# Graph attention in split fp32: the probabilities divided and split before the blocks are moved between partitions

## What was changed

Each row chunk of the probabilities is divided by its sum on ScalarE (weights) before it is turned; the reciprocal is taken per chunk. The turned blocks are split into high and low parts where they lie, and the moves carry both parts, 16 DMAs of 128 KB, straight to where TensorE reads them. The rows of x and adj are permuted on the host for the transposed load and the mask, so that an output chunk consists of one quadrant of each chunk and the moved blocks need no rearranging. TensorE waits for all moves of a graph once, before the first attention product, where it waited for each chunk's low part. The layer norm's scaling on ScalarE (normalise) comes behind the last high part, where it stood between the second and third exponential. The output's multiply-add becomes an add. The last two graphs get the same treatment, with the moves of the last one shared by two queues as before.

```diff
-        q_t = split_pair("q_t")
+
+
+
+        def both_parts(name):
+            return sb(name, [P, 2 * C * D], F32R)
+
+        def parts(t):
+            return tuple(t[:, C * D * h:C * D * h + C * D].rearrange("p (c d) -> p c d", c=C) for h in range(2))
+
+        def in_blocks(t):
+            return t[:].rearrange("p (t h k i j) -> p t h k (i j)", t=S, h=2, i=R, k=R)
+
+        q_both = both_parts("q_both")
+        q_t = parts(q_both)
         v = [split_pair(f"v{k}") for k in range(2)]
-        p_t = split_pair("p_t")
+        p_both = both_parts("p_both")
+        p_t = in_blocks(p_both)
+
+        p_t_last = in_blocks(q_both)
...
-        blocks = sb("blocks", [P, S, R, R, Q])
-
-        p_raw = sb("p_raw", [P, S, R, R, Q])
+
+        blocks = sb("blocks", [P, S, 2, R, R, Q])
+        to_move = blocks[:].rearrange("p s h k i j -> p s h k (i j)")
+        blocks_r = blocks.bitcast(F32R)
...
-            def move_blocks(b, first=False, quadrants=range(S)):
-                sp.wait_ge(turned, STEPS * b + STEPS)
-                if not first:
-                    sp.wait_ge(pt_lo, STEPS * b)
+            def move_blocks(b, to=p_t, quadrants=range(S)):
+
+
+                sp.wait_ge(pt_lo, STEPS * b + STEPS)
                 for s in quadrants:
                     for t in range(S):
-                        sp.dma_start(p_raw[Q * s:Q * s + Q, t], blocks[Q * t:Q * t + Q, s]).then_inc(moved, 16)
+                        sp.dma_start(to[Q * s:Q * s + Q, t].bitcast(F32), to_move[Q * t:Q * t + Q, s]).then_inc(moved, 16)
...
-            def attend(b, par, half, p_pair, i):
-                (p_hi, p_lo), (v_hi_part, v_lo_part) = p_pair, v[par]
-                pe.wait_ge(pt_lo, STEPS * b + i + 1)
+            def attend(b, par, half, p_parts, i):
+                v_hi_part, v_lo_part = v[par]
                 for j in range(R):
-                    pe.matmul(half[i][:], p_hi[:, i, cols(j)], v_hi_part[:, j, :], start=(j == 0), stop=False)
-                    pe.matmul(half[i][:], p_hi[:, i, cols(j)], v_lo_part[:, j, :], start=False, stop=False)
-                    done = pe.matmul(half[i][:], p_lo[:, i, cols(j)], v_hi_part[:, j, :], start=False, stop=(j == R - 1))
+                    p_hi, p_lo = p_parts[:, i, 0, j, :], p_parts[:, i, 1, j, :]
+                    pe.matmul(half[i][:], p_hi, v_hi_part[:, j, :], start=(j == 0), stop=False)
+                    pe.matmul(half[i][:], p_hi, v_lo_part[:, j, :], start=False, stop=False)
+                    done = pe.matmul(half[i][:], p_lo, v_hi_part[:, j, :], start=False, stop=(j == R - 1))
                 done.then_inc(o_ps, 1)
...
                 pe.wait_ge(q_lo, STEPS * b + 2 * STEPS)
+                pe.wait_ge(moved, MOVES * b + MOVES)
                 for i in range(R):
                     attend(b, par, right, p_t, i)
...
+            def weights(b, par, i):
+                act.wait_ge(inv_ready, STEPS * b + i + 1)
+                act.activation(probs[:, i, :], probs[:, i, :], ACT.Copy, scale=row_inv[:, par, i:i + 1]).then_inc(weighted, 1)
...
-            def high_pt(b, i, p_pair, last=False):
-                if last:
-                    act.wait_ge(moved, MOVES * b + END_MOVES)
-                    act.wait_ge(moved_scalar, END_MOVES)
-                else:
-                    act.wait_ge(moved, MOVES * b + MOVES)
-                high(p_pair[0][:, i, :].rearrange("p (k s j) -> p s k j", k=R, s=S), p_raw[:, :, i, :, :], pt_hi)
+            def high_pt(b, i):
+                act.wait_ge(turned, STEPS * b + i + 1)
+                high(blocks_r[:, :, 0, :, i, :], blocks[:, :, 1, :, i, :], pt_hi)
...
                 exponential(b, par, 0, left)
+                weights(b, par, 0)
                 exponential(b, par, 1, left)
+                weights(b, par, 1)
+                exponential(b, par, 2, left)
+                weights(b, par, 2)
+                high_pt(b, 0)
+                exponential(b, par, 3, left)
+                weights(b, par, 3)
+                for i in range(1, R):
+                    high_pt(b, i)
                 if not first:
                     normalise(b - 1, 1 - par)
-                exponential(b, par, 2, left)
-                exponential(b, par, 3, left)
                 act.wait_ge(s_ps, STEPS * b + STEPS)
                 act.wait_ge(xt_loaded, 16 * b + 48)
                 for e in range(C):
                     high_xt(par, e)
                     high_q(b + 1, e, right)
                 for i in range(R):
-                    high_pt(b, i, p_t)
                     high_v(b + 1, 1 - par, i, left)
...
+            def inverse_sum(b, par, i):
+                dve.wait_ge(exp_done, STEPS * b + i + 1)
+                dve.reciprocal(row_inv[:, par, i:i + 1], row_sum[:, par, i:i + 1]).then_inc(inv_ready, 1)
+
             def turn(b, i):
-                dve.wait_ge(exp_done, STEPS * b + i + 1)
-                dve.transpose(blocks[:, :, i, :, :].rearrange("p s k j -> p k s j"),
+                dve.wait_ge(weighted, STEPS * b + i + 1)
+                dve.transpose(blocks[:, :, 1, :, i, :].rearrange("p s k j -> p k s j"),
                               probs[:, i, :].rearrange("p (k s j) -> p k s j", k=R, s=S)).then_inc(turned, 1)
...
-            def low_pt(b, i, p_pair):
+            def low_pt(b, i):
                 dve.wait_ge(pt_hi, STEPS * b + i + 1)
-                split = [t[:, i, :].rearrange("p (k s j) -> p s k j", k=R, s=S) for t in p_pair]
-                low(split[1], p_raw[:, :, i, :, :], split[0], pt_lo)
-
-            def inverse_sums(b, par):
-                dve.wait_ge(exp_done, STEPS * b + STEPS)
-                dve.reciprocal(row_inv[:, par, :], row_sum[:, par, :]).then_inc(inv_ready, 1)
-                dve.wait_ge(inv_ready, b + 1)
-                dve.wait_ge(resid_ready, STEPS * b + STEPS)
+                low(blocks_r[:, :, 1, :, i, :], blocks[:, :, 1, :, i, :], blocks_r[:, :, 0, :, i, :], pt_lo)
 
             def output(b, par, i, half):
                 dve.wait_ge(o_ps, STEPS * b + i + 1)
-                dve.scalar_tensor_tensor(y[par][:, i, :], half[i][:], row_inv[:, par, i:i + 1],
-                                         y[par][:, i, :], ALU.mult, ALU.add).then_inc(y_ready, 1)
+                if i == 0:
+                    dve.wait_ge(resid_ready, STEPS * b + STEPS)
+                dve.tensor_tensor(y[par][:, i, :], half[i][:], y[par][:, i, :], ALU.add).then_inc(y_ready, 1)
...
                 mask_scores(b, par, 0, left)
+                inverse_sum(b, par, 0)
                 mask_scores(b, par, 1, left)
+                inverse_sum(b, par, 1)
                 turn(b, 0)
                 mask_scores(b, par, 2, left)
+                inverse_sum(b, par, 2)
                 turn(b, 1)
+                low_pt(b, 0)
                 mask_scores(b, par, 3, left)
+                inverse_sum(b, par, 3)
                 turn(b, 2)
+                low_pt(b, 1)
                 turn(b, 3)
+                low_pt(b, 2)
+                low_pt(b, 3)
                 for e in range(C):
                     low_xt(b + 2, par, e)
                     low_q(b + 1, e, right)
                 for i in range(R):
-                    low_pt(b, i, p_t)
                     low_v(b + 1, 1 - par, i, left)
                 additive_mask(b + 1)
-                inverse_sums(b, par)
...
+    order = np.arange(L).reshape(L // P, P // Q, Q).transpose(1, 0, 2).reshape(-1)
+    adj = np.asarray(adj)[:, order][:, :, order]
     arrays = {
 
-        "xT": np.ascontiguousarray(x.transpose(0, 2, 1).reshape(B, D // P, P, L).transpose(0, 2, 1, 3)),
+        "xT": np.ascontiguousarray(x[:, order].transpose(0, 2, 1).reshape(B, D // P, P, L).transpose(0, 2, 1, 3)),
         "x": np.ascontiguousarray(x),
-        "adj": np.ascontiguousarray(np.asarray(adj)),
+        "adj": np.ascontiguousarray(adj),
```

More of the change, by code:

```diff
@@ L108, in graph_attention @@
         inv_ready = sem("inv_ready")
+        weighted = sem("weighted")
         resid_ready = sem("resid_ready")
@@ L127, in graph_attention @@
         moved_scalar = sem("moved_scalar")
-        def flat(t):
-            return t[:].rearrange("p s i k j -> p (s i k j)").rearrange("p (c d) -> p c d", c=C)
-        w_raw = [probs[:], flat(blocks), flat(p_raw), y[1][:]]
+        blocks_flat = blocks[:].rearrange("p s h k i j -> p (s h k i j)")
+        w_raw = [probs[:], blocks_flat[:, :C * D].rearrange("p (c d) -> p c d", c=C),
+                 blocks_flat[:, C * D:].rearrange("p (c d) -> p c d", c=C), y[1][:]]
         w_src = [wqT, wkT, wvT, wo]
-        w_part = [v[0], v[1], p_t, q_t]
+        w_part = [v[0], v[1], parts(p_both), q_t]
         left, right = banks[:4], banks[4:]
@@ L209, in _ @@
             load_xt(2)
-            move_blocks(0, first=True)
+            move_blocks(0)
             next_adj(0)
@@ L223, in _ @@
             store_and_load(B - 2, 0)
-            move_blocks(B - 1, quadrants=sync_quadrants)
```

(43 more changed lines are left out.)

## What the kernel has to compute

```python
Q = x @ Wq; K = x @ Wk; V = x @ Wv                  # x: (32, 512, 512) float32
sc = jnp.einsum('bld,bmd->blm', Q, K) * 512 ** -0.5
sc = jnp.where(adj == 0, -jnp.inf, sc)               # a row without neighbours: all zero
w = jax.nn.softmax(sc, axis=-1)
out = jnp.einsum('blm,bmd->bld', w, V)
y = x + out @ Wo + bo
return layer_norm(y, gamma, beta)                    # eps 1e-5, over the last axis
```

## The kernel as it stood

| what | value |
|---|---|
| time, median of 3 (lowest to highest) | 1428.74 us (1428.55 to 1428.78) |
| the profiled execution: its time, its span | 1428.36 us, 1426.6 us |
| TensorE matmul, busy | 1419.1 us (99%), 6248 matmuls |
| VectorE, ScalarE, GpSimd, busy | 841.3 us (59%), 486.4 us (34%), 553.3 us (39%) |
| the DMA queue of the loads, stores and moves | 172.01 MB, 38.1% of 16 engines |
| the moves, blocks to p_raw | 504 of 64 KB, 2.0 us from issue to landing |

### One profiled run, no edit

One profiled execution on the slowest core, in us unless ns is written; L12 is line 12 of the kernel. 1 busy time (PEld: TensorE's weight loads), 2 busy tenths in 40 slices (PEclk: granted clock), 3 DMA queues, 4 the chain that ended last, 5 costly groups with the idle time before them and its releaser, 6 DMA issues.

```text
span 1426.6 us, 17642 instructions
## 1 busy us (share of the span) xinstructions
PE 1419.1 (99%) x6248; PEld 1174.5 (82%) x6248; DVE 841.3 (59%) x1636; ACT 486.4 (34%) x921; POOL 553.3 (39%) x517
## 2 busy tenths in 40 slices
PE   9999999999999999999999999999999999999998
PEld 7888888888888888888888888888888888888886
DVE  5455655656556556556565565565565665655647
ACT  5332343332433323433324333234333243332332
POOL 1123344423344323444233444234442334442445
PEclk9999999999999999999999999999999999999999
DMA  8114432344432344323444323443234443234332
GB/s 287 52 67 148 148 117 67 123 134 147 133 93 92 125 145 147 118 74 117 133 147 140 92 88 125 143 147 118 81 111 131 147 146 93 83 125 142 119 119 89
DMA packets 82865, 173.02 MB, mean 121 GB/s; under 512 B 10656, under 2 KB 10912, under 8 KB 78752
## 3 DMA queue, kind: packets, MB, share of 16 engines
q1 hardware_dynamic: 82320, 172.01, 38.1%
q10 hardware_dynamic: 528, 0.79, 0.2%
HBM read 105.64 MB, written 33.55 MB: 98 GB/s over the span
## 4 chain that ended last, share of the span: by engine, by line
PE 99%; DVE 0%; issue 0%; DVEq 0%
PE bank L242 24%; PE bank L240 24%; PE bank L241 24%; PE bank L268 8%; PE bank L266 8%; PE bank L267 8%; PE bank L286 1%; PE bank L291 1%; PE bank L290 1%; PE bank L277 0%; DVEq L32 0%; DVE y L513 0%; DVE stats L518 0%; DVE mean_var L521 0%; DVE x_t_hi L523 0%
## 5 line engine op out<-in xcount | busy, mean ns | idle before, releaser
L629 POOL TENSOR_TENSOR y<-y,bo_bc 128x512 f32<-128x512 f32 x128 | 161.7, 1296 | 667.6 <-DMA y<-in_x 667.6
L351 ACT ACTIVATE probs<-bank,neg_max 128x512 f32<-128x512 f32 x128 | 87.8, 686 | 522.8 <-DVE neg_max L484 522.8
L643 POOL TENSOR_TENSOR y<-y,gamma_bc 128x512 f32<-128x512 f32 x120 | 151.8, 1299 | 124.8 <-ACT y L357 124.8
L240 PE MATMUL bank<-x_t_hi,m_qk_hi 128*128 128x512 f32 x512 | 199.2, 389 | 0.0
L241 PE MATMUL bank<-x_t_lo,m_qk_hi 128*128 128x512 f32 x512 | 199.2, 389 | 0.0
L242 PE MATMUL bank<-x_t_hi,m_qk_lo 128*128 128x512 f32 x512 | 199.2, 389 | 0.0
L240 PE MATMUL bank<-m_vo_hi,x_t_hi 128*128 128x512 f32 x512 | 199.2, 389 | 0.0
L241 PE MATMUL bank<-m_vo_lo,x_t_hi 128*128 128x512 f32 x512 | 199.2, 389 | 0.0
L242 PE MATMUL bank<-m_vo_hi,x_t_lo 128*128 128x512 f32 x512 | 199.2, 389 | 0.0
L240 PE MATMUL bank<-x_t_hi,q_t_hi 128*128 128x512 f32 x512 | 199.2, 389 | 0.0
L241 PE MATMUL bank<-x_t_lo,q_t_hi 128*128 128x512 f32 x512 | 199.2, 389 | 0.0
(11 more groups left out here) (77 smaller groups left out, 2055.0 us busy)
## 6 DMA issues: line engine op xcount, KB each, us to landing
x_t_raw<-in_xT SPq DMA_DIRECT2D x32, 1024.0 KB, 8.2
adj_raw<-in_adj SPq DMA_DIRECT2D x32, 1024.0 KB, 5.6
y<-in_x SPq DMA_DIRECT2D x32, 1024.0 KB, 5.3
p_raw<-blocks SPq DMA_DIRECT2D x504, 64.0 KB, 2.0
out_y<-y SPq DMA_DIRECT2D x30, 1024.0 KB, 10.2
out_y<-y SPq DMA_DIRECT2D x8, 256.0 KB, 2.1
p_raw<-in_wvT SPq DMA_DIRECT2D x4, 256.0 KB, 5.8
y<-in_wo SPq DMA_DIRECT2D x4, 256.0 KB, 6.0
```

Source lines behind the costliest of these rows:

```text
L240: pe.matmul(bank[:], a_hi[:, c, a_cols], b_hi[:, c, :], start=(c == 0), stop=False)
L629: pool.tensor_tensor(y[par][:, i, :], y[par][:, i, :], bo_bc[:], ALU.add).then_inc(resid_ready, 1)
L643: pool.tensor_tensor(y[par][:, i, :], y[par][:, i, :], gamma_bc[:], ALU.mult).then_inc(scaled, 1)
```

## Forecast, written ahead of the run

TensorE was taken to bound the kernel. Moves landing near 339.6 left 3.4 us, so no wait, and the end changed by below 0.1 us: 1428.7 us, no measurable change, range 1427.4 to 1431.5.

## On the chip

Change in run time: +0.22%.

The changed kernel takes 1431.22 us (median of 21 runs, 1430.20 to 1433.29) where the kernel before takes 1428.28 us beside it: 2.94 us slower, a ratio of 1.0022 with a 95% interval of 1.0016 to 1.0028. The profiled execution took 1432.12 us, 0.9 us above the median.

What follows compares the result with a forecast made beforehand.

Steps and rivals of the forecast that it cites:

- the moves' begin of a graph: Middle graph: the last low part ends near 327.6, 4.0 us later than the turn did, after which the moves start.
- the issue to stay at about 10 us: Middle graph: still 16 moves, issued at 0.63 us each despite twice the bytes; before, their issue took 10.04 us.
- 3.4 us before TensorE needs them: Middle graph: moves land near 339.6, TensorE needs them just before 343.05; 3.4 us left, no wait.
- the last exponential, from which the forecast counted: Middle graph, ahead of the moves: the last exponential starts at 322.08 and ends near 322.9.
- 5.5 us had been put: Middle graph, last exponential to moves: reciprocal and weights about 0.9 us, two turns of 0.71 us, interleaved high and low parts.
- The danger named: Moves at 1.25 us each land near 349.6; TensorE waits about 6.5 us in some 31 graphs; slower had chance 0.14.
- The step that failed: Last graphs: moves go over two queues, and the end is the same but for an add, below 0.1 us.
- a whole graph of slack: Normalising and its store come later by about 9 us, with a whole graph of slack.
- the prediction's own working for a middle graph: Middle graph's moves: DMA engines busy for 0.38 of the stretch, so twice the bytes ask for about 0.76.

Runs made afterwards that it cites:

- the wait taken away: Changed kernel, but the last graph attends with the probabilities of the graph before it, so TensorE does not wait for the last moves: 1430.21 us.
- the outputs' branch taken away and the wait kept: Changed kernel, but ScalarE takes the high part of the last value chunk before its 8 moves of the last graph: 1430.98 us.
- both taken away: Changed kernel, last graph attending with the earlier graph's probabilities and ScalarE taking the last value chunk's high part before its moves: 1429.35 us.

## Afterwards

### Why the prediction was wrong

**The main cause.** Division and splitting now stand ahead of the moves, and the last graph has no next graph's products to hide this longer chain. Its moves begin 7.35 us later than before (1399.95 and 1392.60) and land more slowly (4.0 us and 2.0 us), so two chains of work (branches) that had room before no longer have it: TensorE waits 1.9 us for the moves and then runs 1.7 us longer at the lower clock, and VectorE begins the eight output chunks 2.1 us later (1404.67 and 1402.58). The last output starts 3.52 us later in the profiled execution, and the kernel takes 2.94 us more by the medians. With the division left out of the last graph alone, the kernel took 1428.67 us against 1428.13 us for the kernel before: 0.54 us above it, with an interval that includes no difference. So the division ahead of the last graph's moves is needed for 2.4 of the 2.9 us. It is not needed alone: with only the high parts moved, half the bytes, the kernel stood 1.16 us above before, within an interval that includes no difference too, and with GpSimd adding the bias to one column only, 1.47 us above. Each part had used up room that the others then lacked.

**The graphs in the middle were sized rightly.** The forecast put the moves' begin of a graph at 327.6, and it was 327.84; it took the issue to stay at about 10 us with twice the bytes, and it took 10.08 us; it left 3.4 us before TensorE needs them, and about 3 us were left. The begin was met partly by luck: the last exponential, from which the forecast counted, started 0.74 us later than it assumed (322.82 and 322.08), and from its start to the first move it took 5.0 us where 5.5 us had been put. TensorE shows no wait in any of those graphs. The danger named, moves at the pace of their bytes in each of 31 graphs and 1630 us, did not come about. The measured 1431.22 us lies inside the stated range, 1427.4 to 1431.5 us, but no step of the prediction leads there.

**The step that failed** is the sentence that in the last graphs the moves go over two queues and the end stays the same but for 0.1 us. It was asserted from the two queues and not summed from the rows of the end. The sum would have shown it: before, the first move of the last graph began at 1392.60, the last one had landed at 1399.4, and TensorE began the last attention at 1409.09. From the landing at 1399.4 that is 9.7 us of room. The new chain takes 7.35 us of it ahead of the moves, and the moves themselves, from the first issue to the last landing, take 10.7 us (1399.95 to 1410.65) where they took 6.8 us (1392.6 to 1399.4), 3.9 us more: 11.25 us together, more than there was. TensorE came 0.2 us earlier in this execution, and the sum is about 1.8 us of the wait of 1.9 us. The parts of it:
- VectorE may mask only when the moves of the graph before have landed, because the turned blocks are overwritten in place, and those moves too begin later: the first mask starts 2.0 us later. This is argued from the program and the times, not tried alone. The trace puts this wait down to TensorE, but that bank's matmuls end near 1381.8; the last of the moves was issued at 1381.8, and the moves beside it took 2.5 us to land.
- Reciprocal, weights, high and low parts stand between the masks in the order of VectorE and ScalarE. The fourth mask starts 7.7 us after the first, where it was 7.2 us.
- From the fourth mask to the first move it is 7.3 us, where it was 2.3 us. Here lie the division, the high parts and the low parts, these slowed by GpSimd: one subtraction took 1.85 us. With GpSimd adding the bias to one column only, it took 0.69 us, the moves began 1.0 us earlier and the kernel stood 1.47 us above before. The prediction gave the later normalising and its store a whole graph of slack, and at the end this failed too: the next load of x waits behind that store, it was issued 5.05 us later (1387.81 and 1382.76), and so GpSimd's additions came 5.2 us later (1393.27 and 1388.07), onto the subtractions. That the store is what made them late is read from the timeline, not tried.
- The two queues did not double the pace. The moves' share of the DMA engines was 0.64 of their stretch before, so twice the bytes ask for 1.28 of the same stretch by the prediction's own working for a middle graph, and it was 0.73 of a longer one after. With 64 KB a move two queues took 6.8 us where one took 11.5 us; with 128 KB they took 10.7 us where one took about 11.8 us (327.84 to 339.6). Landing went from 2.0 to 4.0 us. With the high parts alone, 64 KB a move, landing was 2.0 us again and TensorE did not wait.

The Trainium skill states, under "DMA: Bandwidth & Descriptors", section "Issuing engines are not separate DMA queues", that transfers started by different engines run on the same 16 DMA engines, and that more queues only save time in issuing. The landing of 4.0 us in both queues agrees.

**What fell on the way.** The first theory after the result was that TensorE's wait is the whole loss. With the wait taken away the kernel was still 2.08 us above before, because VectorE's outputs, 2.36 us apart from 1405.0 on, then end last. With the outputs' branch taken away and the wait kept it was 2.62 us above before; with both taken away 0.99 us. The two branches overlap and their losses do not add: either alone leaves most of the loss.

**What stays open.** The last 1.0 us of the kernel with neither branch is read from its trace only: one scaling on VectorE took 1.79 us beside a GpSimd addition, 1.0 us more than the others, the last chunks then came 2.5 us apart instead of 2.36, the last step waited 0.44 us for GpSimd, and TensorE waited 0.4 us at the start of that execution. The extra time of 0.54 us without the division is within what the runs can tell from nothing. The wait for the earlier graph's moves could not be tried alone, since it needs a second buffer for the blocks.

### What to carry to other kernels

When work moves ahead of a transfer, sum it twice: for a graph in the middle, where the next graph's products hide it, and for the last one, where nothing does. A slack of several us in the middle says nothing of the end. At the end, list every engine's own queue of remaining work, since removing the wait of the busiest engine only shows the next one, a microsecond behind.

### What the runs showed of the hardware

- A wait of 1.9 us in front of TensorE was followed by a granted clock of 0.60 on average for 4.3 us, matmuls 0.43 us apart, the pace of the lower of its two levels, 1.2 GHz. With a wait of 0.5 us, where GpSimd added the bias to one column only, the matmuls went on 0.23 us apart at a granted clock of 1.00. It seems not to come alike in every execution, though this rests on mean clocks and one trace: with ScalarE's last value chunk put ahead of its moves and nothing else altered, four of eleven executions have a mean clock of 0.997 and took 1432.37 to 1433.36 us, the others 1430.17 to 1431.89 us. The change itself, with the same wait, spreads over 3 us too, and its profiled execution has the lower clock.
- VectorE's subtraction between two operands in SBUF took 0.69 us alone and up to 1.85 us beside GpSimd's additions, and 0.69 us again once these were taken away. The Trainium skill, "SBUF — State Buffer", section "SBUF: two separate sides", states that VectorE with two SBUF inputs and GpSimd lock each other out of a shared port pair for a whole instruction. The durations agree: GpSimd's additions take 1.3 us, and the subtraction grew by 1.2 us.
- Issue on one queue stayed at about 0.6 us per move whether it carried 64 or 128 KB. On two queues at once the 128 KB moves took a median 0.95 us each on SyncE's.
